# Loading the context as 96 partitions and a rest, with x issued from ScalarE's queue

## The chip, the cores and the metric

The kernel runs on one core of a Trainium2 chip. The metric is the time of one execution on the device in microseconds, the median of several runs.

## The reference

One layer: cross attention by autocorrelation, then a feed-forward network with simulated quantisation.

```python
def _L0_xattn_ref(queries, keys, values, Wq, bq, Wk, bk, Wv, bv, Wo, bo):
    q = (queries @ Wq + bq).reshape(B, Lq, H, DK)      # Lq = 2048, H = 16, DK = 16
    k = (keys @ Wk + bk).reshape(B, Lk, H, DK)         # Lk = 1601, padded with zeros to 2048
    v = (values @ Wv + bv).reshape(B, Lk, H, DK)
    ...
    qf = jnp.fft.rfft(qt)
    kf = jnp.fft.rfft(kt)
    c = qf.real * kf.real + 1j * -(qf.imag * kf.imag)
    corr = jnp.fft.irfft(c, n=Lq).astype(qt.dtype)
    agg = _time_delay_agg_inference(vt, corr)          # softmax over the top 15 delays of the mean correlation
    out = jnp.transpose(agg, (0, 3, 1, 2)).reshape(B, Lq, H * DK)
    return out @ Wo + bo

x = x + _L0_xattn_ref(_layernorm(x, axis=-1), ctx_1024, ctx_1024, ...)
x = x + _L0_ffn_ref(_layernorm(x, axis=-1), ...)
```

All inputs and the output are float32; x is 1 x 2048 x 256, the context 1 x 1601 x 256.

## The kernel before

Time is split as t = 16 a + b: row a (0 to 127) is a partition, and the 16 values of b with 256 channels each lie in its 4096 columns. The context fills 100 partitions and one row of a 101st. A first Fourier step multiplies each block of 128 channels by the table F: 64 matmuls for the context (8 units `CD` of four, L938) and 64 for the normalised x (8 units `XD`, L985). A unit fills one of eight PSUM banks, which are taken in a fixed order, and ScalarE or VectorE copies it out. Between the context units and the x units TensorE forms the products of the query and key weights (`GG`, L945) and of the biases (`SM`, L952 to L958), and between the two halves of the x units the product of value and output weights (`WVO`, L976); then comes the query projection (L1000). All loads are issued by SyncE in one queue: F, the context in five pieces, the column vectors, two quarters of x, the query and key weights, the other two quarters of x, and the rest. VectorE takes the statistics of x by halves, and of each half VectorE normalises the first four blocks b and ScalarE the other four.

Of the kernel before, what the change touches and what calls it, by code (L numbers as in the profile page):

```python
# [18 lines left out]
NA, NB = 128, 16  # L19
NS, NG, NJ = 64, 16, 4  # L20
NM = 32
TOPK = int(2 * np.log(T))
AF = TC // NB


def shape_tables():
# [66 lines left out]
def build(nc, x, ctx_in, wqT, wkT, wvT, wo, winT, wout, cols, rows, tab, out, at):  # L93
# [6 lines left out]
    with es:  # L100
# [187 lines left out]
        def filled(eng, stage, i):  # L288
            eng.wait_ge(S["pe"], nth[stage, i] + 1)
# [11 lines left out]
        @block.sync  # L301
        def _(sp):
            c3 = ctx_in[0, 0:AF * NB, :].rearrange("(a b) d -> a b d", b=NB)
            cs = cx.rearrange("p (b d) -> p b d", b=NB)
            sp.dma_start(tb("F"), tab[:, at["F"][0]:at["F"][1]]).then_inc(S["ld_F"], 16)
            sp.dma_start(cs[0:AF, 0:2, :], c3[:, 0:2, :]).then_inc(ld_ctx[0], 16)
            sp.dma_start(cs[AF:AF + 1, 0, :], ctx_in[0, AF * NB:TC, :]).then_inc(ld_ctx[4], 16)
            sp.dma_start(cs[0:AF, 2:4, :], c3[:, 2:4, :]).then_inc(ld_rest, 16)
            for i in range(1, 4):
                sp.dma_start(cs[0:AF, 4 * i:4 * i + 4, :], c3[:, 4 * i:4 * i + 4, :]).then_inc(ld_ctx[i], 16)  # L310
            sp.dma_start(colv[:], cols).then_inc(S["ld_col"], 16)
            x3 = x[0].rearrange("(a b) d -> a (b d)", b=NB)
            for i in range(4):
                sp.dma_start(xs[:, 1024 * i:1024 * i + 1024], x3[:, 1024 * i:1024 * i + 1024]).then_inc(ld_xs[i], 16)
                if i == 1:
                    for w_s, w in ((wqT_s, wqT), (wkT_s, wkT)):
                        sp.dma_start(w_s, w.rearrange("(h p) n -> p h n", p=128)).then_inc(S["ld_wqk"], 16)
            sp.dma_start(wvT_s, wvT.rearrange("(h p) n -> p h n", p=128)).then_inc(S["ld_wv"], 16)
            sp.dma_start(wo_s, wo.rearrange("(h p) n -> p h n", p=128)).then_inc(S["ld_wv"], 16)
            sp.dma_start(tabs[:, at["UT"][0]:NCONST], tab[:, at["UT"][0]:NCONST]).then_inc(S["ld_tab"], 16)  # L320
            sp.dma_start(rowv[:], rows[0:1, :].to_broadcast([128, 2 * D])).then_inc(S["ld_row"], 16)
            sp.dma_start(wraw[:, 0:2048].rearrange("p (f d) -> p f d", f=8),
                         winT.rearrange("(f p) d -> p f d", p=128)).then_inc(S["ld_win"], 16)
            sp.dma_start(wraw[:, 2048:4096].rearrange("p (f d) -> p f d", f=8),
                         wout.rearrange("(f p) d -> p f d", p=128)).then_inc(S["ld_wout"], 16)

            os3 = cx.rearrange("p (g c) -> p g c", g=NG)
            or3 = ct.rearrange("p (b c) -> p b c", b=NB)
            for i in range(8):
                sp.wait_ge(S["os_a" if i % 2 == 0 else "os_d"], i // 2 + 1)  # L330
                for g in (2 * i, 2 * i + 1) if i % 2 else (2 * i,) if i else ():
                    sp.dma_start(or3[8 * g:8 * g + 8], os3[:, g, :]).then_inc(spec_in[i], 16)  # L332
                if i == 1:
                    sp.wait_ge(S["bo_ready"], 1)
                    sp.dma_start(or3[0:8], os3[:, 0, :]).then_inc(spec_in[0], 16)
            o3 = out[0].rearrange("(a b) d -> a (b d)", b=NB)
            for i in range(8):
                sp.wait_ge(S["o_ready"], i + 1)
                sp.dma_start(o3[:, 512 * i:512 * i + 512], xs[:, 512 * i:512 * i + 512]).then_inc(S["out_done"], 16)
            sp.wait_ge(S["out_done"], 8 * 16)  # L340
# [72 lines left out]
        def _(act):  # L413
# [3 lines left out]
            def link(ins_):  # L417
                linked[0] += 1
                ins_.then_inc(S["act_link"], 1)
                act.wait_ge(S["act_link"], linked[0])  # L420

            act.wait_ge(S["pool_const"], 1)
            a.activation(warm[:, 0:1], one, ACT.Sqrt)
            for i in range(8):
                filled(act, "CD", i)
                a.copy(spread(ct, i % 2, i // 2), bank("CD", i).rearrange("p (b s r) -> p b s r", b=4, r=2)).then_inc(S["ct_ready"], 1)  # L426
            x3 = xs.rearrange("p (b d) -> p b d", b=NB)
            xh3 = xh.rearrange("p (b d) -> p b d", b=NB)
            y3 = yn.rearrange("p (b d) -> p b d", b=NB)

            def normalise_x(k):
                act.wait_ge(S["var_ready"], k + 1)
                a.activation(sd[:, 8 * k:8 * k + 8], mv[:, 8 * k:8 * k + 8, 1], ACT.Sqrt, bias=eps).then_inc(S["sd_ready"], 1)
                act.wait_ge(S["rs_ready"], k + 1)
                for b in range(8 * k + 4, 8 * k + 8):
                    ins_ = a.activation(xh3[:, b, :], x3[:, b, :], ACT.Identity, bias=nmr[:, b:b + 1], scale=rs[:, b:b + 1])
                ins_.then_inc(S["xh_a"], 1)

            normalise_x(0)
            filled(act, "GG", 0)  # L440
            a.copy(wqk[:].rearrange("p h n -> p (h n)"), bank("GG", 0)).then_inc(S["wqk_ready"], 1)
            filled(act, "SM", 0)
            link(a.copy(wqbk[:], bank("SM", 0)[:, 0:D]))
            link(a.copy(bqbk, bank("SM", 0)[:, D + 2:D + 3]))
            a.mul(bqk, bank("SM", 0)[:, D:D + 2], float(NA)).then_inc(S["qc_ready"], 1)
            normalise_x(1)
            for i in range(0, 8, 2):
                if i == 4:
                    filled(act, "WVO", 0)
                    a.copy(wvo[:].rearrange("p h n -> p (h n)"), bank("WVO", 0)).then_inc(S["wvo_ready"], 1)  # L450
                filled(act, "XD", i)
                a.copy(spread(xt, 0, i // 2), bank("XD", i).rearrange("p (b s r) -> p b s r", b=4, r=2)).then_inc(S["xt_a"], 1)
            filled(act, "BVO", 0)
            a.copy(bvo[:], bank("BVO", 0)[:, 0:D]).then_inc(S["bvo_ready"], 1)
            act.wait_ge(S["ld_tab"], 16)
# [131 lines left out]
        def _(dve):  # L587
# [23 lines left out]
                                       src[0:NS, 0:NM].rearrange("s (r b) -> s b r", r=2).unsqueeze(1).to_broadcast([NS, NG, NB, 2]),  # L611
                                       tb("G", NS).unsqueeze(2).unsqueeze(3).to_broadcast([NS, NG, NB, 2]), ALU.mult)

            def normalise_x(k):
                dve.wait_ge(S["sd_ready"], k + 1)
                reciprocal_root(v, 8 * k, 8 * k + 8, link, v.reciprocal(rs[:, 8 * k:8 * k + 8], sd[:, 8 * k:8 * k + 8])).then_inc(S["rs_ready"], 1)
                for b in range(8 * k, 8 * k + 4):
                    ins_ = v.tensor_scalar(xh3[:, b, :], x3[:, b, :], mv[:, b, 0:1], rs[:, b:b + 1], ALU.subtract, ALU.mult)
                ins_.then_inc(S["xh_d"], 1)

            dve.wait_ge(S["ld_col"], 16)
            v.tensor_copy(bkb, colv[:, 0:2].unsqueeze(2).to_broadcast([128, 2, 128])).then_inc(S["bkb_ready"], 1)  # L622
            v.tensor_copy(bvb, colv[:, 4:6].unsqueeze(2).to_broadcast([128, 2, 128])).then_inc(S["bvb_ready"], 1)

            def statistics_x(*chunks):
                for i in chunks:
                    dve.wait_ge(ld_xs[i], 16)
                    for b in range(4 * i, 4 * i + 4):
                        ins_ = v.bn_stats(st[:, b, :], x3[:, b, :])
                    if i % 2:  # L630
                        link(ins_)
                        for b in range(4 * i - 4, 4 * i + 4):
                            ins_ = v.bn_aggr(mv[:, b, :], st[:, b, :])
                        ins_.then_inc(S["var_ready"], 1)

            statistics_x(0, 1)
            dve.wait_ge(S["var_ready"], 1)
            normalise_x(0)
            statistics_x(2, 3)
            dve.wait_ge(S["var_ready"], 2)  # L640
            normalise_x(1)
            for k in range(1, 8, 2):
                filled(dve, "XD", k)
                v.tensor_copy(spread(xt, 1, k // 2), bank("XD", k).rearrange("p (b s r) -> p b s r", b=4, r=2))\
                 .then_inc(S["xt_d"], 1)

            dve.wait_ge(S["qc_ready"], 1)
            dve.wait_ge(S["xh_a"], 2)
            for b in range(NB):
                ins_ = v.tensor_tensor_reduce(out=cx[:, 256 * b:256 * b + 256], in0=xh3[:, b, :], in1=wqbk[:], scale=1.0, scalar=0.0,  # L650
                                              op0=ALU.mult, op1=ALU.add, accum_out=qb[:, b:b + 1])
# [259 lines left out]
        def _(pe):  # L911
# [13 lines left out]
            keep_clock(0, 16)  # L925
            pe.wait_ge(S["ld_F"], 16)
            pe.wait_ge(ld_ctx[4], 16)
            for i in range(8):
                bq, h = i // 2, i % 2
                if h == 0:  # L930
                    pe.wait_ge(ld_ctx[bq], 16)
                o = take_bank(pe, "CD", i)
                for k in range(4):
                    if i == 0 and k == 2:
                        pe.wait_ge(ld_rest, 16)
                    b = 4 * bq + k
                    n = AF + 1 if b < TC - AF * NB else AF
                    last = t.matmul(o[:, 128 * k:128 * k + 128], cx[0:n, 256 * b + 128 * h:256 * b + 128 * h + 128],  # L938
                                    F[0:n, :], start=True, stop=True)
                done(last)  # L940
# [29 lines left out]
            for i in range(8):  # L970
# [7 lines left out]
                    done(last)  # L978
                bq, h = i // 2, i % 2
                if h == 0:  # L980
                    pe.wait_ge(S["xh_a" if bq % 2 else "xh_d"], bq // 2 + 1)
                o = take_bank(pe, "XD", i)
                for k in range(4):
                    b = 4 * bq + k
# [259 lines left out]
```

## Time and profile before

| | |
|---|---|
| median of 3 runs | 211.53 us (209.88 to 212.04) |
| the profiled execution, its own time | 211.53 us |
| its span in the profile | 209.7 us |
| PE busy | 170.5 us, 81% of the span |
| DVE busy | 141.3 us, 67% |
| ACT busy | 108.1 us, 52% |
| mean granted TensorE clock | 0.933 |
| chain that ended last | PE 56%, DMA 17%, DVE 12%, SP's sequencer 6%, ACT 4% |

PE is TensorE (matmuls), PEld its weight loads, DVE VectorE, ACT ScalarE, POOL GpSimd, SP SyncE; SPq is SyncE's sequencer, which issues transfers. The span counts from the start of the profiled execution to its last instruction. Busy shares are averages over the whole span. The chain that ended last is followed back from the last instruction, at each step to what released it. PEclk is the TensorE clock that was granted, as a share of full speed (1.00 is 2.4 GHz, 0.50 is 1.2 GHz).

### The profile page before, as it was taken

What the parts mean: (1) busy time and instruction counts of PE and PEld (TensorE: products, weight loads), DVE (VectorE), ACT (ScalarE), POOL (GpSimd) and SP (SyncE); (2) the same over time, 40 slices, a digit from 0 to 9 for tenths busy, and PEclk for the clock granted to TensorE, in tenths of its full rate; (3) what the DMA queues carried; (4) which work ended last, traced back from release to release, by engine and by line L of the source; (5) the groups of instructions that cost most, each with busy time, mean ns of one, the idle gap of its engine ahead of it and who ended that gap; (6) DMA issues with size and microseconds to landing.
All of it is one profiled execution on the core that took longest, in us unless ns stands there. A gap on an engine that the chain in (4) does not pass through costs nothing.

```text
span 209.7 us, 2751 instructions
## 1 busy us (share of the span) xinstructions
PE 170.5 (81%) x1002; PEld 121.5 (58%) x1002; DVE 141.3 (67%) x331; ACT 108.1 (52%) x170; POOL 26.4 (13%) x31
## 2 busy tenths in 40 slices
PE   7399999999999988996000097968999997999992
PEld 5398995448986657972000042854444454888881
DVE  0008977994458879968000048897999788999975
ACT  2234677433056104650000016799998985999940
POOL 8000000003000000230000000400096000422000
PEclk9957999999999999999855579999999999999999
DMA  3899992000000000177555200000000000000315
GB/s 113 231 287 415 401 330 78 0 5 0 0 3 0 0 0 2 29 88 72 64 61 62 28 0 0 0 3 0 0 2 0 3 0 0 0 3 20 131 52 200
DMA packets 7988, 14.06 MB, mean 67 GB/s; under 512 B 819, under 2 KB 5556, under 8 KB 7848
## 3 DMA queue, kind: packets, MB, share of 16 engines
q1 hardware_dynamic: 7656, 13.37, 23.9%
q0 software_dynamic: 320, 0.53, 1.6%
q8 instruction: 8, 0.13, 0.3%
q14 instruction: 4, 0.03, 0.1%
HBM read 9.70 MB, written 2.10 MB: 56 GB/s over the span
## 4 chain that ended last, share of the span: by engine, by line
PE 56%; DMA 17%; DVE 12%; SPq 6%; ACT 4%; issue 3%; POOL 1%; DVEq 0%
PE ps L1183 12%; DMA arena<-arena 10%; PE ps L1000 7%; PE ps L1153 6%; PE ps L1158 6%; DMA arena<-wkT_dram 6%; PE ps L966 4%; PE ps L1017 4%; PE ps L985 4%; SPq L332 3%; DVE sm L788 2%; PE ps L1091 2%; PE ps L1025 2%; PE ps L1125 2%; PE ps L1101 2%
## 5 line engine op out<-in xcount | busy, mean ns | idle before, releaser
L1183 PE MATMUL ps<-woutq,arena 128*128 128x256 f16 x256 | 28.7, 273 | 1.3 <-ACT arena L579 0.7
L1183 PEld LDWEIGHTS ps<-woutq,arena 128*128 128x128 f16 x256 | 24.7, 98 | 5.4 <-ACT arena L579 1.5
L1125 PE MATMUL ps<-arena,tabs 128*128 128x512 f32 x16 | 8.8, 709 | 22.4 <-DMA arena<-arena 22.4
L564 ACT ACTIVATE arena<-ps,colv,sm 128x512 f32<-128x512 f32 x32 | 23.7, 780 | 2.0 <-PE ps L1158 0.5
L888 DVE SCALAR_TENSOR_TENSOR arena<-scr,sm,arena 128x1024 f16<-128x1024 int16 x16 | 21.3, 1373 | 0.0
L867 DVE TENSOR_REDUCE sm<-arena 128x1 f32<-128x1024 f32 (+1 forms) x17 | 18.9, 1148 | 2.5 <-ACT arena L564 2.5
L531 ACT COPY arena<-ps 128x512 f32<-128x512 f32 x6 | 3.5, 576 | 31.3 <-PE ps L1125 31.3
L1125 PEld LDWEIGHTS ps<-arena,tabs 128*128 128x128 f32 x16 | 3.6, 232 | 27.6 <-issue 27.6
L1153 PE MATMUL ps<-arena,winq 128*128 128x512 bf16 x64 | 18.6, 379 | 0.3 <-ACT arena L556 0.3
L1158 PE MATMUL ps<-arena,winq 128*128 128x512 bf16 x64 | 18.6, 379 | 0.0
L779 DVE TENSOR_TENSOR arena<-ps,arena 128x512 f32<-128x512 f32 x2 | 1.4, 692 | 24.2 <-PE ps L1125 24.2
L579 ACT ACTIVATE arena<-arena,sm 128x1024 f16<-128x1024 f32 x15 | 16.4, 1134 | 0.0
L966 PE MATMUL ps<-wvo,arena 128*128 128x256 f32 x64 | 15.4, 386 | 0.0
L938 PE MATMUL ps<-tabs,arena 100*128 100x128 f32 (+1 forms) x64 | 11.2, 353 | 3.6 <-DMA arena<-ctx_in_dram 3.6
L1000 PE MATMUL ps<-arena,wqk 128*128 128x512 f32 x32 | 14.0, 594 | 0.1
L921 PE MATMUL ps<-ones 128*128 128x256 bf16 x90 | 12.7, 298 | 1.0 <-POOL ones L361 1.0
L966 PEld LDWEIGHTS ps<-wvo,arena 128*128 128x128 f32 x64 | 11.6, 190 | 3.2 <-issue 1.9
L938 PEld LDWEIGHTS ps<-tabs,arena 100*128 100x128 f32 (+1 forms) x64 | 10.6, 260 | 4.2 <-DMA arena<-ctx_in_dram 4.0
L921 PEld LDWEIGHTS ps<-ones 128*128 128x128 bf16 x90 | 9.3, 107 | 2.8 <-POOL ones L361 1.0
L402 POOL TENSOR_TENSOR arena<-arena,rowv 128x4096 f32<-128x4096 f32 x1 | 8.9, 8901 | 16.2 <-DVE arena L842 16.2
L426 ACT COPY arena<-ps 128x512 f32<-128x512 f32 x8 | 4.8, 598 | 11.7 <-PE ps L938 11.7
L622 DVE COPY arena<-colv 128x256 f32<-128x256 f32 x1 | 0.3, 294 | 15.6 <-DMA colv<-cols_dram 15.6
(218 smaller groups left out, 307.1 us busy)
## 6 DMA issues: line engine op xcount, KB each, us to landing
tabs<-tab_dram SPq DMA_DIRECT2D x1, 2424.0 KB, 18.2
arena<-x_dram SPq DMA_DIRECT2D x4, 512.0 KB, 13.5
out_dram<-arena SPq DMA_DIRECT2D x8, 256.0 KB, 2.1
arena<-arena SPq DMA_DIRECT2D x12, 128.0 KB
arena<-ctx_in_dram SPq DMA_DIRECT2D x3, 400.0 KB
arena<-winT_dram SPq DMA_DIRECT2D x1, 1024.0 KB, 16.9
arena<-wout_dram SPq DMA_DIRECT2D x1, 1024.0 KB, 19.1
arena<-arena POOLq DMA_DIRECT2D x4, 128.0 KB, 12.7
```

Source lines behind the costliest of these rows:

```text
L564: a.activation(H[:, f, 512 * c:512 * c + 512], bank("M1", n), ACT.Gelu, bias=colv[:, 6 + f:7 + f], scale=sc1[:, f:f + 1]).then_inc(S["h_re ...
L579: a.mul(piece(Hhi, n), piece(H, n), hrf[:, n % 8:n % 8 + 1]).then_inc(S["hhi_ready"], 1)
L867: ins_ = v.tensor_reduce(hm[:, n + k[0]:n + k[0] + 1], H[:, f + k[0]:f + k[0] + k[1], 512 * c:512 * c + 512], AX.XY, ALU.max, apply_absolu ...
L888: v.scalar_tensor_tensor(out=part, in0=scr16[:, n % 4, :], scalar=rf[:, f:f + 1], in1=piece(Hhi, n), op0=ALU.mult, op1=ALU.subtract).then_ ...
L921: last = t.matmul(o[:, 0:256], ones[:].bitcast(bf16)[:, 0:128], ones[:].bitcast(bf16), start=True, stop=True)
L938: last = t.matmul(o[:, 128 * k:128 * k + 128], cx[0:n, 256 * b + 128 * h:256 * b + 128 * h + 128], F[0:n, :], start=True, stop=True)
L966: last = t.matmul(o[:, 256 * m:256 * m + 256], ct[:, c0:c0 + 128], wvo[:, k, :], start=(k == 0), stop=(k == 1))
L1000: last = t.matmul(o, wqk[:, k, 128 * h:128 * h + 128], xt[:, 2048 * k + 512 * c:2048 * k + 512 * c + 512], start=(k == 0), stop=(k == 1))
L1125: done(t.matmul(o, tb("FT"), ct[:, 512 * i:512 * i + 512], start=(i < OPENED), stop=True))
L1153: t.matmul(o[k], winq[:, h, fs], yhi[:, h, 512 * c:512 * c + 512], start=(h == 0), stop=False)
L1158: last = t.matmul(o[k], winq[:, h, fs], ylo[:, h, 512 * c:512 * c + 512], start=False, stop=(h == 1))
L1183: return t.matmul(o[k // 2][:, 256 * (k % 2):256 * (k % 2) + 256], part[:, t0:t0 + 128], woutq[:, f, :], start=start, stop=stop)
```

## The change

The context is loaded in quarters of 96 partitions; partitions 96 to 99 come in one transfer with all their columns, and TensorE waits for that transfer ahead of the first context matmul. The four quarters of x are issued by ScalarE, ahead of its first activation; the query and key weights follow the context in SyncE's queue. Of x, blocks 0 to 7 are normalised by ScalarE alone (after the copy of `GG`), blocks 8 to 11 by VectorE, and blocks 12 to 15 by ScalarE. The order of the work on both engines is changed accordingly.

```diff
@@ sync
-            sp.dma_start(cs[0:AF, 0:2, :], c3[:, 0:2, :]).then_inc(ld_ctx[0], 16)
+            sp.dma_start(cs[0:AM, 0:4, :], c3[0:AM, 0:4, :]).then_inc(ld_ctx[0], 16)
+            sp.dma_start(cs[AM:AF, :, :], c3[AM:AF, :, :]).then_inc(ld_rest, 16)
             sp.dma_start(cs[AF:AF + 1, 0, :], ctx_in[0, AF * NB:TC, :]).then_inc(ld_ctx[4], 16)
-            sp.dma_start(cs[0:AF, 2:4, :], c3[:, 2:4, :]).then_inc(ld_rest, 16)
             for i in range(1, 4):
-                sp.dma_start(cs[0:AF, 4 * i:4 * i + 4, :], c3[:, 4 * i:4 * i + 4, :]).then_inc(ld_ctx[i], 16)
+                sp.dma_start(cs[0:AM, 4 * i:4 * i + 4, :], c3[0:AM, 4 * i:4 * i + 4, :]).then_inc(ld_ctx[i], 16)
             sp.dma_start(colv[:], cols).then_inc(S["ld_col"], 16)
-            x3 = x[0].rearrange("(a b) d -> a (b d)", b=NB)
-            for i in range(4):
-                sp.dma_start(xs[:, 1024 * i:1024 * i + 1024], x3[:, 1024 * i:1024 * i + 1024]).then_inc(ld_xs[i], 16)
-                if i == 1:
-                    for w_s, w in ((wqT_s, wqT), (wkT_s, wkT)):
-                        sp.dma_start(w_s, w.rearrange("(h p) n -> p h n", p=128)).then_inc(S["ld_wqk"], 16)
+            for w_s, w in ((wqT_s, wqT), (wkT_s, wkT)):
+                sp.dma_start(w_s, w.rearrange("(h p) n -> p h n", p=128)).then_inc(S["ld_wqk"], 16)
@@ scalar
+            xin = x[0].rearrange("(a b) d -> a (b d)", b=NB)
+            for i in range(4):
+                act.dma_start(xs[:, 1024 * i:1024 * i + 1024], xin[:, 1024 * i:1024 * i + 1024]).then_inc(ld_xs[i], 16)
             act.wait_ge(S["pool_const"], 1)
             a.activation(warm[:, 0:1], one, ACT.Sqrt)
@@
-            def normalise_x(k):
+            def deviation_x(k):
                 act.wait_ge(S["var_ready"], k + 1)
                 a.activation(sd[:, 8 * k:8 * k + 8], mv[:, 8 * k:8 * k + 8, 1], ACT.Sqrt, bias=eps).then_inc(S["sd_ready"], 1)
-                act.wait_ge(S["rs_ready"], k + 1)
-                for b in range(8 * k + 4, 8 * k + 8):
+
+            def normalise_x(q):
+                act.wait_ge(S["rs_ready"], q // 2 + 1)
+                for b in range(4 * q, 4 * q + 4):
                     ins_ = a.activation(xh3[:, b, :], x3[:, b, :], ACT.Identity, bias=nmr[:, b:b + 1], scale=rs[:, b:b + 1])
                 ins_.then_inc(S["xh_a"], 1)
...
+            context(0, 1, 2, 3, 4, 5)
+            deviation_x(0)
+            context(6, 7)
             filled(act, "GG", 0)
             a.copy(wqk[:].rearrange("p h n -> p (h n)"), bank("GG", 0)).then_inc(S["wqk_ready"], 1)
+            normalise_x(0)
+            normalise_x(1)
             filled(act, "SM", 0)
             link(a.copy(wqbk[:], bank("SM", 0)[:, 0:D]))
             link(a.copy(bqbk, bank("SM", 0)[:, D + 2:D + 3]))
             a.mul(bqk, bank("SM", 0)[:, D:D + 2], float(NA)).then_inc(S["qc_ready"], 1)
-            normalise_x(1)
...
+            x_spectrum(0)
+            deviation_x(1)
+            x_spectrum(2)
+            normalise_x(3)
+            filled(act, "WVO", 0)
+            a.copy(wvo[:].rearrange("p h n -> p (h n)"), bank("WVO", 0)).then_inc(S["wvo_ready"], 1)
+            x_spectrum(4, 6)
@@ vector
-            statistics_x(0, 1)
-            dve.wait_ge(S["var_ready"], 1)
-            normalise_x(0)
-            statistics_x(2, 3)
-            dve.wait_ge(S["var_ready"], 2)
-            normalise_x(1)
+            statistics_x(0)
+            link(statistics_x(1))
+            moments_x(0)
...
+            statistics_x(2)
+            roots_x(0)
+            link(statistics_x(3))
+            moments_x(1)
+            roots_x(1)
+            dve.wait_ge(S["rs_ready"], 2)
+            for b in range(8, 12):
+                ins_ = v.tensor_scalar(xh3[:, b, :], x3[:, b, :], mv[:, b, 0:1], rs[:, b:b + 1], ALU.subtract, ALU.mult)
+            ins_.then_inc(S["xh_d"], 1)
@@ tensor
             pe.wait_ge(S["ld_F"], 16)
             pe.wait_ge(ld_ctx[4], 16)
+            pe.wait_ge(ld_rest, 16)
             for i in range(8):
...
-                    if i == 0 and k == 2:
-                        pe.wait_ge(ld_rest, 16)
@@
-                    pe.wait_ge(S["xh_a" if bq % 2 else "xh_d"], bq // 2 + 1)
+                    pe.wait_ge(*(S["xh_d"], 1) if bq == 2 else (S["xh_a"], (1, 2, 0, 3)[bq]))
```

`AM` is 96, `AF` is 100. `context` and `x_spectrum` hold the copies of `CD` and of the even `XD` units, unchanged; `statistics_x`, `moments_x` and `roots_x` hold VectorE's former steps on x.

## Rows read from the trace of the kernel before

**Rows 1.** Busy time by stretch: start:end us, engines, PEclk, DMA share, GB/s.
```profile
8.00:10.00 2.00, 0.00 (x0) 0.00 (x0) 0.00 (x0) 0.05 (x1) 0.00 (x0) 1.00 0.98 268
...
12.00:14.00 2.00, 2.00 (x11) 1.92 (x11) 0.00 (x0) 0.66 (x2) 0.00 (x0) 0.50 1.07 261
...
20.00:22.00 2.00, 2.00 (x11) 1.74 (x11) 1.53 (x8) 0.84 (x3) 0.00 (x0) 1.00 1.15 459
```

**Rows 2.** The chain that ended last: start us, us, what.
```profile
6.39 12.87 DMA arena<-wkT_dram
19.30 1.99 PE ps L945 x8
...
23.39 3.68 PE ps L985 x32
```

**Rows 3.** Timeline: start us, us, engine, line, op, out<-in, count.
```profile
10.16 8.96 PE L938 MATMUL ps<-tabs,arena 100*128 100x128 f32 x48 [2.74 <-DMA arena<-ctx_in_dram]
...
21.39 2.07 ACT L436 ACTIVATE arena<-arena,sm 128x256 f32<-128x256 f32 x4 [1.16 <-DVE sm L348]
```

More of the change, by code:

```diff
@@ L23 @@
 AF = TC // NB
+AM = 96
 def shape_tables():
@@ L420, in link, with context @@
                 act.wait_ge(S["act_link"], linked[0])
+            xin = x[0].rearrange("(a b) d -> a (b d)", b=NB)
+            for i in range(4):
+                act.dma_start(xs[:, 1024 * i:1024 * i + 1024], xin[:, 1024 * i:1024 * i + 1024]).then_inc(ld_xs[i], 16)
             act.wait_ge(S["pool_const"], 1)
             a.activation(warm[:, 0:1], one, ACT.Sqrt)
-            for i in range(8):
-                filled(act, "CD", i)
-                a.copy(spread(ct, i % 2, i // 2), bank("CD", i).rearrange("p (b s r) -> p b s r", b=4, r=2)).then_inc(S["ct_ready"], 1)
+            def context(*units):
+                for i in units:
+                    filled(act, "CD", i)
+                    a.copy(spread(ct, i % 2, i // 2), bank("CD", i).rearrange("p (b s r) -> p b s r", b=4, r=2)).then_inc(S["ct_ready"], 1)
             x3 = xs.rearrange("p (b d) -> p b d", b=NB)
@@ L429, in _, with x_spectrum @@
             y3 = yn.rearrange("p (b d) -> p b d", b=NB)
-            def normalise_x(k):
+            def deviation_x(k):
                 act.wait_ge(S["var_ready"], k + 1)
                 a.activation(sd[:, 8 * k:8 * k + 8], mv[:, 8 * k:8 * k + 8, 1], ACT.Sqrt, bias=eps).then_inc(S["sd_ready"], 1)
-                act.wait_ge(S["rs_ready"], k + 1)
-                for b in range(8 * k + 4, 8 * k + 8):
+            def normalise_x(q):
+                act.wait_ge(S["rs_ready"], q // 2 + 1)
+                for b in range(4 * q, 4 * q + 4):
                     ins_ = a.activation(xh3[:, b, :], x3[:, b, :], ACT.Identity, bias=nmr[:, b:b + 1], scale=rs[:, b:b + 1])
                 ins_.then_inc(S["xh_a"], 1)
-            normalise_x(0)
+            def x_spectrum(*units):
+                for i in units:
+                    filled(act, "XD", i)
+                    a.copy(spread(xt, 0, i // 2), bank("XD", i).rearrange("p (b s r) -> p b s r", b=4, r=2)).then_inc(S["xt_a"], 1)
+            context(0, 1, 2, 3, 4, 5)
+            deviation_x(0)
+            context(6, 7)
             filled(act, "GG", 0)
             a.copy(wqk[:].rearrange("p h n -> p (h n)"), bank("GG", 0)).then_inc(S["wqk_ready"], 1)
+            normalise_x(0)
+            normalise_x(1)
             filled(act, "SM", 0)
@@ L445, in _ @@
             a.mul(bqk, bank("SM", 0)[:, D:D + 2], float(NA)).then_inc(S["qc_ready"], 1)
-            normalise_x(1)
[L447 to L452, printed above, removed]
+            x_spectrum(0)
[5 more added lines that the diff above has]
+            x_spectrum(4, 6)
             filled(act, "BVO", 0)
@@ L612, in spread_bins, with roots_x, statistics_x, moments_x @@
                                        tb("G", NS).unsqueeze(2).unsqueeze(3).to_broadcast([NS, NG, NB, 2]), ALU.mult)
-            def normalise_x(k):
+            def roots_x(k):
                 dve.wait_ge(S["sd_ready"], k + 1)
                 reciprocal_root(v, 8 * k, 8 * k + 8, link, v.reciprocal(rs[:, 8 * k:8 * k + 8], sd[:, 8 * k:8 * k + 8])).then_inc(S["rs_ready"], 1)
-                for b in range(8 * k, 8 * k + 4):
-                    ins_ = v.tensor_scalar(xh3[:, b, :], x3[:, b, :], mv[:, b, 0:1], rs[:, b:b + 1], ALU.subtract, ALU.mult)
-                ins_.then_inc(S["xh_d"], 1)
+            def statistics_x(i):
+                dve.wait_ge(ld_xs[i], 16)
+                for b in range(4 * i, 4 * i + 4):
+                    ins_ = v.bn_stats(st[:, b, :], x3[:, b, :])
+                return ins_
+            def moments_x(k):
+                for b in range(8 * k, 8 * k + 8):
+                    ins_ = v.bn_aggr(mv[:, b, :], st[:, b, :])
+                ins_.then_inc(S["var_ready"], 1)
+                dve.wait_ge(S["var_ready"], k + 1)
+            statistics_x(0)
+            link(statistics_x(1))
+            moments_x(0)
             dve.wait_ge(S["ld_col"], 16)
@@ L623, in _ @@
             v.tensor_copy(bvb, colv[:, 4:6].unsqueeze(2).to_broadcast([128, 2, 128])).then_inc(S["bvb_ready"], 1)
[L625 to L634, printed above, removed]
-            statistics_x(0, 1)
-            dve.wait_ge(S["var_ready"], 1)
-            normalise_x(0)
-            statistics_x(2, 3)
-            dve.wait_ge(S["var_ready"], 2)
-            normalise_x(1)
+            statistics_x(2)
[7 more added lines that the diff above has]
+            ins_.then_inc(S["xh_d"], 1)
             for k in range(1, 8, 2):
@@ L647, in _ @@
             dve.wait_ge(S["qc_ready"], 1)
-            dve.wait_ge(S["xh_a"], 2)
+            dve.wait_ge(S["xh_a"], 3)
             for b in range(NB):
```

## The prediction

> Up to the query projection the kernel is bound by TensorE, and behind it by the loads. The context lands slowly: from 8 to 10 us the queues are busy for 0.98 of the time and move only 268 GB/s, where they move 459 GB/s from 20 to 22 us [rows 1]. TensorE stands idle meanwhile, and its granted clock then falls to 0.50, so that 48 context transforms take 8.96 us; at the 3.68 us for 32 of the later transforms they would take 5.5 us [rows 1, 2, 3]. The first weight product starts at 19.30 us, when the key weights have landed, and ends at 21.29 us [rows 2].
>
> The change takes x out of the queue ahead of the weights, and 96 partitions spread more evenly over 16 DMA engines. But x now competes with the context, and the first transform needs a whole 96-partition quarter and the rest: I expect it at about 6.5 us instead of 4.3 us. All 64 transforms then take 7.4 us, and I add 2.2 us for a low clock and waits between quarters, about two thirds of what the low clock costs now (3.5 us). They end at 16.1 us, the product at 18.1 us: 3.2 us gained. Against it, ScalarE normalises two quarters one after the other at 2.07 us each, only after it has copied that product out [rows 3]. The first x transform starts some 0.8 us later behind the product than now, and the work on x after it waits 0.3 us more: 1.1 us lost. Later stages are bound by TensorE and by chains of small steps, so the net 2.1 us should reach the end: 211.5 - 2.1 = 209.4 us.
>
> It ends on the other side if x and context together still move only some 268 GB/s: then the weights land at about 19 us as before, the product gains nothing, and the 1.1 us on ScalarE with a first start later in the low clock give about 213 us.
>
> I predict 209.4 us, between 206.8 and 212.0 us, with chances of 0.47 for faster by over 1%, 0.44 for within 1%, 0.09 for slower by over 1%.

## The result: slower by 1.1%

| | before | after |
|---|---|---|
| median of 12 runs | 210.62 us (209.83 to 213.01) | 213.17 us (212.16 to 214.54) |
| ratio after/before, 95% interval | | 1.0114 (1.0084 to 1.0145) |
| the profiled execution, its own time | 211.53 us | 213.44 us |
| its span | 209.7 us | 211.6 us |
| first context transform starts | 4.31 us | 11.61 us |
| the 64 context transforms end | 19.12 us | 22.00 us |
| weight product ends | 21.29 us | 23.74 us |
| query projection starts | 33.57 us | 37.04 us |

The medians differ by 2.55 us; the two profiled executions by 1.9 us. Executions fall into faster and slower ones whatever the kernel, and the ratios here and below compare only those within 1.5% of their kernel's fastest, so a ratio can differ from that of the medians.

The same stretches as in [rows 1], of the kernel after: start:end, length, busy time and count of PE, PEld, DVE, ACT and POOL, then PEclk, DMA share, GB/s.

```profile
8.00:10.00 2.00, 0.00 (x0) 0.00 (x0) 0.00 (x0) 0.00 (x0) 0.00 (x0) 0.50 0.88 90
...
12.00:14.00 2.00, 2.00 (x11) 2.00 (x11) 1.93 (x12) 0.31 (x1) 0.00 (x0) 0.50 1.04 262
14.00:16.00 2.00, 2.00 (x11) 2.00 (x10) 0.00 (x0) 0.89 (x2) 0.00 (x0) 0.50 1.04 283
16.00:18.00 2.00, 2.00 (x11) 2.00 (x11) 0.00 (x0) 0.59 (x1) 0.00 (x0) 0.52 1.02 222
...
20.00:22.00 2.00, 2.00 (x19) 2.00 (x19) 1.97 (x8) 1.41 (x3) 0.00 (x0) 1.00 1.20 444
```

TensorE is idle from 8 to 10 us as before, but its clock is already at 0.50, and the queues move 90 GB/s where they moved 268. The slow rate, here 222 to 283 GB/s, now lasts to 18 us, where it ended at 14 us. From 20 to 22 us it is 444 GB/s, as it was before (459). TensorE's wait at the start, from the list of waits (engine, line, releaser: us in total, times, longest):

```profile
PE ps L954 <- DMA arena<-ctx_in_dram: 7.1, 1, 7.1
```

The chain that ended last, where [rows 2] had the key weights; L954 is the context transform, L961 the weight product, L441 ScalarE's normalisation, L1001 the x transform, L1016 the query projection:

```profile
2.04 9.35 DMA arena<-ctx_in_dram
11.39 0.21 issue
11.61 10.39 PE ps L954 x64
22.00 1.74 PE ps L961 x8
...
24.35 3.94 ACT arena L441 x8
...
32.21 3.84 PE ps L1001 x32
...
37.04 13.97 PE ps L1016 x32
...
101.72 19.47 DMA arena<-arena
```

The weights are no longer on it: the weight product follows the context transforms without a wait. The context is in their place, with 9.35 us from issue to landing. That is not the first quarter but the smallest piece, the single row of the 101st partition (L309), issued right behind the four partitions 96 to 99; the first quarter is L307:

```profile
L307 SPq DMA_DIRECT2D arena<-ctx_in_dram x1: 413/413/413, 1.2 to 1.2; - x1
DMA to landing us min/median/max: 7.4/7.4/7.4
...
L309 SPq DMA_DIRECT2D arena<-ctx_in_dram x1: 223/223/223, 2.0 to 2.0; - x1
```

By the landings in the trace the first quarter is there at 8.54 us, the four partitions at 11.35 and the row at 11.39 us. The key weights, issued at 5.21 us, land 15.8 us later, at 21.0 us. That is later than before (19.26 us), though x no longer stands ahead of them in their queue:

```profile
arena<-wkT_dram SPq DMA_DIRECT2D x1, 256.0 KB, 15.8
```

The last line of the chain is a stage far behind, in which the spectra are copied from partition to partition; it is taken up at the end.

And the rows that answer to [rows 3], of the timeline after:

```profile
11.61 10.39 PE L954 MATMUL ps<-tabs,arena 101*128 101x128 f32 x64 [7.12 <-DMA arena<-ctx_in_dram]
...
24.25 4.04 ACT L441 ACTIVATE arena<-arena,sm 128x256 f32<-128x256 f32 x8
```

### The profile page after: what moved, and what is told of

It reads as the page before. It is cut to its first block, busy times and chain, and to the rows that moved or that the text cites. A ratio compares the mean times of both kernels' runs of the same rounds, so it can differ in the third digit from the quotient of the medians.

```text
span 211.6 us, 2752 instructions
## 1 busy us (share of the span) xinstructions
PE 170.8 (81%) x1002; PEld 121.5 (57%) x1002; DVE 140.2 (66%) x327; ACT 109.9 (52%) x174; POOL 26.3 (12%) x31
## 4 chain that ended last, share of the span: by engine, by line
PE 58%; DMA 14%; DVE 12%; ACT 7%; SPq 4%; issue 3%; POOL 1%; DVEq 0%
PE ps L1199 12%; DMA arena<-arena 9%; PE ps L1016 7%; PE ps L1169 6%; PE ps L1174 6%; PE ps L954 5%; DMA arena<-ctx_in_dram 4%; PE ps L982 4%; SPq L329 4%; PE ps L1033 4%; PE ps L1141 3%; ACT arena L441 2%; PE ps L1001 2%; PE ps L1107 2%; PE ps L1041 2%
## 5 line engine op out<-in xcount | busy, mean ns | idle before, releaser
L1141 PE MATMUL ps<-arena,tabs 128*128 128x512 f32 x16 | 9.7, 772 | 20.5 <-DMA arena<-arena 20.5
L954 PE MATMUL ps<-tabs,arena 100*128 100x128 f32 (+1 forms) x64 | 10.4, 343 | 7.1 <-DMA arena<-ctx_in_dram 7.1
L954 PEld LDWEIGHTS ps<-tabs,arena 100*128 100x128 f32 (+1 forms) x64 | 10.2, 257 | 7.5 <-issue 7.5
L1016 PE MATMUL ps<-arena,wqk 128*128 128x512 f32 x32 | 14.0, 594 | 0.1
L635 DVE BATCH_NORM_STATS2 sm<-arena 128x6 f32<-128x256 f32 x16 | 5.6, 413 | 10.5 <-DMA arena<-x_dram 10.5
## 6 DMA issues: line engine op xcount, KB each, us to landing
tabs<-tab_dram SPq DMA_DIRECT2D x1, 2424.0 KB, 16.3
```

The source lines that it names most:

```text
L1016: last = t.matmul(o, wqk[:, k, 128 * h:128 * h + 128], xt[:, 2048 * k + 512 * c:2048 * k + 512 * c + 512], start=(k == 0), stop=(k == 1))
L1141: done(t.matmul(o, tb("FT"), ct[:, 512 * i:512 * i + 512], start=(i < OPENED), stop=True))
```

## The experiments

The first four ran on one chip beside the kernel before (median 210.93 us, but from 206.82 to 213.53), the last two on another (median 210.9, from 207.21 to 211.83). The spread of the kernel before is wide there, so most verdicts below rest on where the stages stand in the trace, of one execution each. The changed kernel was not timed again beside them; a comparison with it is one with the runs of the section above, where the kernel before had a median of 210.62 us. "Theory" and "rival" in the expectations are the explanations that a run was to tell apart.

### The queue of x alone

```diff
 sync (kernel before)
-            x3 = x[0].rearrange("(a b) d -> a (b d)", b=NB)
-            for i in range(4):
-                sp.dma_start(xs[...], x3[...]).then_inc(ld_xs[i], 16)
 scalar
+            for i in range(4):
+                act.dma_start(xs[...], xin[...]).then_inc(ld_xs[i], 16)
             act.wait_ge(S["pool_const"], 1)
```

The key and query weights, which stood between the second and the third quarter of x, now follow the column vectors directly.

> The kernel before, with one part of the change: the four quarters of x are issued by ScalarE ahead of its first activation, and the key and query weights follow the context in SyncE's queue. In the profiles the first context transform starts at 4.31 us before and at 11.61 us after, and the 64 transforms end at 19.12 and 22.00 us. Theory Q (x, issued beside the context, takes about half of the transfer rate and so delays the context; the low clock comes earlier and lasts longer): most of that delay is here. The first transforms start between 6 and 10 us, the 64 end between 20.5 and 22.5 us, and the kernel is 1.0 to 2.5 us slower than before (about 211.6 to 213.1 us against 210.6). Rival S (the rest of four partitions, and the wait for it and for a whole quarter, delay the start): nothing of it is in this kernel, so the first transform starts within 1 us of 4.3 us and the time is that of before within 0.5 us, or below it. Rival N (ScalarE's longer order after the weight product): time as before.

Measured: 214.3 us median (212.23 to 216.28, 4 runs), ratio to before 1.018 (0.992 to 1.045). PE in the timeline:

```profile
6.84 0.68 PE L937 MATMUL ps<-tabs,arena 101*128 101x128 f32 x4 [2.27 <-DMA arena<-ctx_in_dram]
11.73 2.93 PE L937 MATMUL ps<-tabs,arena 100*128 100x128 f32 x12 [4.20 <-DMA arena<-ctx_in_dram]
15.52 8.74 PE L937 MATMUL ps<-tabs,arena 100*128 100x128 f32 x48 [0.87 <-DMA arena<-ctx_in_dram]
```

With the old context pieces the first two blocks land at about 6.8 us in place of 4.3, and the transforms end at 24.26 us, 5.1 us later than before and later than the 22.5 us expected. The query projection starts at 38.46 us. Theory Q has the stages right in their direction, with a larger loss than it expected; rival S, a start within 1 us of 4.3 us, falls for this kernel. The interval of the time is too wide to settle anything.

### The split of the context alone

```diff
 sync (kernel before)
+            sp.dma_start(cs[0:AM, 0:4, :], c3[0:AM, 0:4, :]).then_inc(ld_ctx[0], 16)
+            sp.dma_start(cs[AM:AF, :, :], c3[AM:AF, :, :]).then_inc(ld_rest, 16)
...
 tensor
             pe.wait_ge(ld_ctx[4], 16)
+            pe.wait_ge(ld_rest, 16)
...
```

The other three quarters have 96 partitions too, and the former wait for the second piece goes.

> The kernel before, with one part of the change: the context in quarters of 96 partitions and the rest of four partitions in one transfer, for which TensorE waits ahead of the first transform; x stays in SyncE's queue behind it. Theory Q: the context lands alone, so the first transform starts by about 6 to 7 us, the 64 transforms end at 18 to 20 us, and the time is within 1 us of before (209.6 to 211.6 us). Rival S: four packets of 16384 bytes at 1.6 us each are at fault, and the first transform starts at 9 us or later; the 64 transforms end at 21 us or later and the kernel is 1.0 to 2.5 us slower than before.

Measured: 210.01 us median (206.31 to 210.16, 4 runs), within the spread of the kernel before. In the timeline, of an execution of 210.08 us, and in the list of transfers:

```profile
7.92 10.25 PE L938 MATMUL ps<-tabs,arena 101*128 101x128 f32 x64 [3.71 <-DMA arena<-ctx_in_dram]
...
arena<-wkT_dram SPq DMA_DIRECT2D x1, 256.0 KB, 10.0
```

The first transform starts 3.6 us later than before, a little later than expected, but no wait follows: the 64 end at 18.17 us, 0.95 us earlier than before, and the query projection starts at 32.34 us, 1.2 us earlier. Rival S falls in its size, since neither the start nor the end is as late as it said. It is not empty: the first quarter has landed at 5.57 us, and TensorE waits for the four partitions until 7.67 us. What pays for that is the rest of the load: the last context quarter lands at 12.38 us in place of 15.36, and the key weights, issued at 6.30 us, at 16.3 us in place of 19.26.

### The new order of the work on x alone

```diff
 (the changed kernel, with the loads of before)
-            sp.dma_start(cs[0:AM, 0:4, :], c3[0:AM, 0:4, :]).then_inc(ld_ctx[0], 16)
-            sp.dma_start(cs[AM:AF, :, :], c3[AM:AF, :, :]).then_inc(ld_rest, 16)
+            sp.dma_start(cs[0:AF, 0:2, :], c3[:, 0:2, :]).then_inc(ld_ctx[0], 16)
...
-            for i in range(4):
-                act.dma_start(xs[...], xin[...]).then_inc(ld_xs[i], 16)
```

> The kernel before, with one part of the change: the order of the work on x on ScalarE, VectorE and TensorE (blocks 0 to 7 normalised by ScalarE alone after the copy of the weight product, and so on), all loads as before. Theory N in its weak form (it adds to what the loads cost): from the end of the weight product to the start of the query projection it was 12.28 us before and is 13.3 us after in the profiles, so this kernel is 0.5 to 1.1 us slower than before, and the 64 context transforms end at 19.1 us as before. Theory N in its strong form (it is the main cause): 2 us slower or more. If nothing of it reaches the end: within 0.3 us of before.

Measured: 212.31 us median (210.61 to 213.39, 4 runs), ratio 1.017 (1.001 to 1.034). The context transforms end at 18.87 us, close to the 19.1 us expected. Its chain of waits:

```profile
7.21 13.64 DMA arena<-x_dram
20.84 0.02 issue
20.86 1.41 DVE sm L636 x4
...
23.22 2.08 ACT arena L442 x4
25.30 0.04 issue
25.34 5.46 PE ps L1003 x32
```

The query projection starts at 37.10 us, 3.5 us later than before, not the 0.5 to 1.1 us expected. The new order puts the statistics of the third quarter of x ahead of the roots of the first half, and with the old loads this quarter lands only at 20.8 us. TensorE waits 1.65 us for the first normalised quarter and then runs 32 transforms in 5.46 us, where they took 3.68 us before; from 26 to 30 us the granted clock is 0.55 and 0.59. At the query projection this is a loss as large as the strong form of theory N has it, but it hangs on the old loads: in the changed kernel the third quarter is there in time (15.79 us), and the order costs less.

### x back in SyncE's queue, all else changed

```diff
 sync (the changed kernel)
+            for i in range(4):
+                sp.dma_start(xs[...], x3[...]).then_inc(ld_xs[i], 16)
+                if i == 1:
+                    for w_s, w in ((wqT_s, wqT), (wkT_s, wkT)):
...
 scalar
-            for i in range(4):
-                act.dma_start(xs[...], xin[...]).then_inc(ld_xs[i], 16)
```

> The changed kernel, with x alone put back: SyncE issues it behind the context, two quarters ahead of the key and query weights and two behind them, as before; the context in 96 partitions and a rest and the new order on ScalarE are kept. Theory Q: the 64 context transforms end 2 to 4 us earlier than in the changed kernel (at 18 to 20 us), and the time comes down to within about 1 us of before: 210.5 to 211.7 us, what remains being ScalarE's order. Rival S: the first transform still starts at 9 us or later, and the time stays at about 213 us. Rival N in its strong form: it stays above 212.5 us too, with the context transforms done by 20 us.

Measured: 209.27 us median (207.95 to 210.89, 10 runs). All ten runs are below all twelve of the changed kernel; the medians differ by 3.9 us, and it is faster than the 210.5 to 211.7 us expected. The ratio to before is 1.0064 (1.0008 to 1.012), so it is not shown to be a gain on the kernel before. The chain:

```profile
1.64 5.91 DMA arena<-ctx_in_dram
7.55 0.25 issue
7.80 10.10 PE ps L955 x64
17.90 1.74 PE ps L962 x8
...
32.99 7.10 PE ps L1017 x16
```

The first transform starts 3.8 us earlier than in the changed kernel, the 64 end 4.1 us earlier, the weight product ends 4.1 us earlier (19.64 us) and the query projection starts 4.05 us earlier. The spans of the two profiled executions differ by as much, 207.7 and 211.6 us. Theory Q holds. Against the split alone, the new order on ScalarE costs 0.65 us here (32.99 and 32.34 us). Its stretches:

```profile
12.00:14.00 2.00, 2.00 (x13) 2.00 (x13) 0.76 (x3) 0.80 (x2) 0.00 (x0) 1.00 1.02 377
14.00:16.00 2.00, 2.00 (x20) 2.00 (x20) 1.98 (x6) 1.22 (x2) 0.00 (x0) 1.00 1.07 391
```

The rate is 377 GB/s from 12 us on, where the changed kernel has 222 to 283 GB/s until 18 us. Summed over the stretches of 2 us (GB/s times 2 us), both kernels have moved the same by 12 us, 2.34 and 2.35 MB. But of the changed kernel's bytes by then 1.42 MB went through ScalarE's queue, and those are x.

### x from ScalarE's queue, but after the first context quarter

```diff
 scalar (the changed kernel)
+            act.wait_ge(ld_ctx[0], 16)
+            act.wait_ge(ld_rest, 16)
             for i in range(4):
                 act.dma_start(xs[...], xin[...]).then_inc(ld_xs[i], 16)
```

> The changed kernel, but ScalarE waits for the first context quarter and the rest of four partitions before it issues x, still from its own queue. Theory Q1 (what costs is that x takes transfer rate from the context while TensorE waits for it): the first transform starts at about 7.8 us, as with x put back into SyncE's queue, the 64 transforms end by about 18 to 19.5 us, the query projection starts by 34.5 us, and the time is 208.5 to 211 us, against about 213.2 us for the changed kernel. Rival Q2 (a second queue as such is slow, or ScalarE's issuing is, wherever it stands): the transforms still end at 21 us or later and the time stays at 212.5 us or above.

Measured: 219.2 us median (214.74 to 219.76, 4 runs); the profiled execution is the one of 214.74 us. PE and DVE in the timeline:

```profile
7.96 9.71 PE L956 MATMUL ps<-tabs,arena 101*128 101x128 f32 x64 [3.38 <-DMA arena<-ctx_in_dram]
...
17.50 1.89 PE L963 MATMUL ps<-arena 128*128 128x256 f32 x8
...
22.24 1.40 DVE L637 BATCH_NORM_STATS2 sm<-arena 128x6 f32<-128x256 f32 x4 [3.69 <-DMA arena<-x_dram]
...
24.71 2.07 PE L970 MATMUL ps<-arena 128*128 128x256 f32 x4 [5.32 <-DVE arena L650]
```

The time is where Q2 had it, but the transforms are where Q1 had them, from 7.96 to 17.67 us. The run says less on the second queue than it was meant to: x is issued from 7.73 us on, but the first packet of ScalarE's queue moves at 12.43 us, when the last context quarter has landed (11.90 us). So it shows once more what the context does with no x in flight, and not what the two do side by side after the first quarter. What costs the time is that x then comes too late. SyncE has run ahead with the tables and the other weights, the second quarter of x shares the engines with them and lands at 22.2 us, and TensorE waits 5.32 us for VectorE, whose small copies stand behind the statistics. The granted clock falls to 0.50 again (24 to 32 us), and the query projection starts at 41.30 us.

### TensorE kept busy until the context is there

```diff
 tensor (the changed kernel)
-            keep_clock(0, 16)
+            keep_clock(0, 72)
```

> The changed kernel with 72 in place of 16 filler matmuls ahead of the first context transform, so that TensorE is busy to about 9 to 12 us and its clock has less cause to fall; the computation is that of the changed kernel. In the profile of the changed kernel the transforms run at half the clock to 18.1 us, but the last context quarter lands only at about 19.6 us. Theory L (the late landing of the context is what costs, and the low clock lies inside that wait): full-clock transforms wait for the last quarter, the 64 end at 21 to 22 us against 22.00 us, and the kernel gains at most 1 us on the changed one (212.2 to 213.2 us). Rival C (the earlier and longer low clock is what costs): the 64 transforms end at 19.5 us or earlier and the time falls by 2 us or more, to 211.2 us or below.

Measured: 213.46 us median (213.19 to 213.50, 4 runs), as the changed kernel (213.17 us). The clock is 1.00 in every stretch to 38 us. The chain:

```profile
3.55 16.38 DMA arena<-ctx_in_dram
19.93 0.04 issue
19.97 2.05 PE ps L954 x16
22.02 1.74 PE ps L961 x8
...
37.06 3.24 PE ps L1016 x7
```

Each quarter of the transforms now takes 2.05 us and then waits: the four start at 11.19, 14.04, 17.02 and 19.97 us. The end is where it was, 22.02 against 22.00 us. Theory L holds: the landing of the last context quarter sets the end, at 19.93 us here and 19.66 us in the changed kernel. A full-speed quarter behind 19.66 us would end at 21.7 us, so by this estimate the low clock costs the changed kernel 0.3 us at most, and the time shows none of it.

## Why the prediction was wrong

The forecast was 209.4 us, 2.1 us faster than 211.5; the measured median is 213.17 us, 2.55 us above that of before, an outcome that the forecast gave a chance of 0.09.

**The main cause: x takes transfer time from the context.** Issued from ScalarE's queue at 0.72 us, x shares the DMA engines with the context from the start: of 2.36 MB moved by 12 us, 1.42 MB are x. The first context transform starts at 11.61 us in place of 4.31, and the 64 end at 22.00 in place of 19.12 us. With x alone put back into SyncE's queue behind the context, all else changed, the first transform starts at 7.80 us, the 64 end at 17.90 us, the query projection starts at 32.99 in place of 37.04 us, and the kernel takes 209.27 us in place of 213.17 (timed apart; the kernel before had medians of 210.93 and 210.62 us beside them). The other way round, with x's queue alone changed in the kernel before, the 64 transforms end 5.1 us later than before (24.26 us). The loss also holds a stretch from 8 to 10 us in which the queues move only 90 GB/s, which no kernel without the early x shows; how much of the loss is plain sharing and how much is that stretch was not separated. The Trainium skill, "DMA: Bandwidth & Descriptors", section "Queues, rings and completion order", says that SyncE and ScalarE each own a ring on the same 16 DMA engines and that an engine takes packets from its rings by turns. By that rule x gets a share wherever both have packets waiting; the trace agrees, with 0.54 MB from ScalarE's queue and 0.52 MB from SyncE's between 10 and 14 us. What the runs do not show is how x from ScalarE's queue would do if it were issued only behind the first quarter: in the run that tried it, x was issued from 7.73 us on, but its first packet moved at 12.43 us, behind the whole context. Why it came so late is open.

These are the landings by the semaphore events of each trace, in us:

| | before | only the context split changed | only x's queue changed | changed kernel | the same, x back behind the context |
|---|---|---|---|---|---|
| first context quarter | 5.78 | 5.57 | 11.68 | 8.54 | 6.11 |
| four partitions and the single row, both | | 7.67 | | 11.39 | 7.55 |
| second quarter | 10.12 | 9.19 | 15.48 | 14.29 | 8.84 |
| third quarter | 12.90 | 10.77 | 17.84 | 17.42 | 10.54 |
| last quarter | 15.36 | 12.38 | 20.09 | 19.66 | 12.11 |
| key weights | 19.26 | 16.32 | 21.55 | 20.98 | 16.04 |

In the first and third column the first quarter comes in two halves, and the first transforms need only the first half (4.17 and 6.64 us).

**The step that failed: the start of the transforms at 6.5 us and the end of them at 16.1 us.** The forecast charged 2.2 us for both x beside the context and the wait for a whole quarter with its rest. The start was 5.1 us later than forecast. Of that 3.8 us are x (it is 7.80 us with x back). The other 1.3 us are the split itself: even with x back, the quarter is there at 6.11 us and TensorE waits for the four partitions until 7.55 us. In the changed kernel that wait for the small pieces behind a quarter that has landed is 2.85 us, from 8.54 to 11.39 us. The end was 5.9 us later than forecast, 4.1 us of it from x and 1.8 us not.

**The key weights went the wrong way too.** The forecast had the weight product start at 16.1 us, since x no longer stands ahead of the weights in their queue. The key weights landed at 21.0 us, 1.7 us later than before. They stand behind the context in that queue, and x, though in the other queue, slows both: with x back in SyncE's queue, two quarters of it ahead of the weights, they land at 16.0 us. In the changed kernel this delayed nothing, since the transforms ended later still.

**That 96 partitions spread better was right.** With the split alone changed, the last context quarter lands at 12.38 in place of 15.36 us and the key weights at 16.3 in place of 19.26 us. The transforms start later (7.92 us) but run without a wait, end 0.95 us earlier, and the query projection starts 1.2 us earlier (32.34 against 33.57 us). The section "Why a DMA increments its semaphore by 16 and not by 1" of the same page of the Trainium skill says that 100 partitions go to 10 engines and 96 to 16. The trace agrees: the landing of each large context load comes from 10 engines before, and that of each quarter of 96 partitions from 16, and from 2 to 6 us the DMA share is 0.62 and 0.56 before and 0.98 and 0.93 with the split. With x beside the context next to nothing of the gain is left: the last quarter lands at 19.66 us with 96 partitions and at 20.09 us with 100.

**The low clock was given a price that it does not have here.** The forecast charged 2.2 us for a low clock and waits. With 56 filler matmuls more ahead of the transforms, which only keep TensorE busy, the granted clock stays at 1.00 and the 64 transforms end at 22.02 us, the same as at 22.00 us with the low clock to 18 us, and the kernel takes 213.46 us. Full-speed transforms only wait for the next quarter of the context. Where the context is early, the price is real and above the forecast: with x back behind it the 64 take 10.10 us without a wait, where at the 3.68 us for 32 they would take 7.4.

**ScalarE's 1.1 us was right in size.** ScalarE now normalises two quarters of x behind the copy of the weight product. From the end of that product to the query projection it was 12.28 us before and is 13.30 us after, 1.0 us more: the first x transform starts 2.6 us behind the product where it was 2.0 us, and the rest comes later. With x back behind the context the query projection starts 0.65 us later than with the split alone. But this holds only where the third quarter of x lands early: with all loads as before and only the order changed, the query projection starts at 37.10 us in place of 33.57, since the statistics of that quarter (landed at 20.8 us) stand ahead of the roots of the first half.

**Not all of the loss reached the end.** The query projection starts 3.5 us later (37.04 in place of 33.57 us). Taken one after the other, the split gives 1.2 us back there, the order on ScalarE and VectorE costs 0.65 us and x's queue 4.05 us; in another order the shares would differ, as x's queue alone costs 4.9 us. The medians differ by 2.55 us, the profiled executions by 1.9 us. In the profiles the stage in which spectra are copied between partitions, from its first chained issue to the last landing, took 29.5 us before (90.16 to 119.66) and 27.6 us after (93.63 to 121.19), so it gives 1.9 us back. Why that stage is shorter was not tried.

**The way out to the other side had the right number, in part by luck.** It said about 213 us if x and the context together still move only some 268 GB/s. They did: the mean from 4 to 18 us was 249 GB/s, and 270 GB/s before. But it let the weights land at 19 us and the product lose nothing, where they landed at 21.0 us and the product ended 2.45 us later; the 1.9 us that the copies of the spectra gave back brought the sum near its number again.

## What to carry to other kernels

A load moved to another engine's queue was issued beside the others here, not behind them, and took its share of the same transfer rate from the load that was needed first. Before moving one, add up the bytes that must land before the first waiting instruction can start. If that instruction waits for several pieces, look which lands last: here it was four partitions and one row, 2.85 us behind the quarter of 96. Do not hold the load back with a late wait either, if the other queue meanwhile runs ahead: what kept the order here was one queue in order of need. And before charging for a low clock, look whether the engine or its input ends the stretch.

## What the runs showed that was not expected

- From 8 to 10 us the changed kernel moves 90 GB/s at a DMA share of 0.88, and the same kernel with more filler matmuls shows it again (90 GB/s, 0.86). With the queue of x alone changed it is 320 GB/s. The four packets of 16384 bytes, those of the four partitions, are in flight from 6.9 to 10.2 us and take 0.9 to 2.6 us each. With x back behind the context they are in flight from 3.7 to 6.4 us, and there is a milder dip there, 140 GB/s at a share of 0.88 from 4 to 6 us. So the dips go with these packets, and the deep one with x beside them; that they are the cause was not tried. At 268 GB/s the missing bytes of the 2 us would take 1.3 us, an estimate of what the dip costs.
- The low rate goes with the context: it rises when the context has landed or nearly so, at 12 to 14 us with x behind the context and at 18 us or later with x beside it. Packets of 4096 bytes take 0.16 us in the median from 15 to 17 us with x back, where they are x, and 0.25 us from 7 to 9 us, where they are context. With both in flight it can be higher: with x's queue alone changed it is 320 to 328 GB/s from 4 to 10 us, and 216 to 279 GB/s from 10 to 20 us, when most of x is through. Why the context is slow stays open.
- The granted clock in the rows seems to miss low stretches. With x back behind the context it reads 1.00 from 8 to 12 us, and with the split alone 0.50, yet both run 10 and then 11 or 12 transforms in 2 us, without a wait. From 14 to 18 us, at 1.00 in both, they run 20 or 21. The pace of the matmuls is the safer reading.
- From the query projection's start to the last landing of the copied spectra, the time tends to be the shorter the later it starts. With the start in brackets it is 85.8 us with the split alone (32.34), 84.6 us with x back (32.99), 86.1 us before (33.57), 84.2 us after (37.04), 84.4 us with more fillers (37.06), 82.4 us with the new order of the work on x alone (37.10), 82.4 us with the queue of x alone (38.46) and 80.8 us with x after the first quarter (41.30). These are single executions, at nearly the same start they differ by up to 2.0 us, and the cause is open.
